# Step orders of their own for the filling and the two emptying segments of a software pipeline, and VectorE making half of the sine products in the last one

**Profiler page.** One profiled execution on the slowest core, in us unless ns is written; L12 is line 12 of the kernel. 1 busy time (PEld: TensorE's weight loads), 2 busy tenths in 40 slices (PEclk: granted clock), 3 DMA queues, 4 the chain that ended last, 5 costly groups with the idle time before them and its releaser, 6 DMA issues.

```text
span 2524.0 us, 49969 instructions
## 1 busy us (share of the span) xinstructions
PE 1853.8 (73%) x19185; PEld 1133.2 (45%) x19185; DVE 1595.8 (63%) x2771; ACT 1388.5 (55%) x1959; POOL 681.1 (27%) x836
## 2 busy tenths in 40 slices
PE   4637577878787787878687787878687775676555
PEld 2324334545455454535455354535455344443434
DVE  5446657586766857586766857586766853564333
ACT  3516466657575655657475655667475653464333
POOL 1100014142332414142322414142322414232331
PEclk8869798989899998989898998989898997788878
DMA  4000000000000000000000000000000000000000
GB/s 118 1 5 1 1 5 1 2 1 2 10 2 1 1 11 2 2 1 2 10 2 1 1 11 2 2 1 2 11 2 1 1 5 1 1 1 5 1 1 5
DMA packets 20875, 14.77 MB, mean 6 GB/s; under 512 B 6819, under 2 KB 19469, under 8 KB 20621
## 3 DMA queue, kind: packets, MB, share of 16 engines
q1 hardware_dynamic: 20621, 11.32, 1.6%
HBM read 9.21 MB, written 2.10 MB: 4 GB/s over the span
## 4 chain that ended last, share of the span: by engine, by line
PE 49%; DVE 22%; issue 9%; ACT 9%; DVEq 7%; ACTq 2%; POOL 1%; POOLq 1%; DMA 0%; SPq 0%
PE ring L1085 11%; PE ring L1162 7%; DVE neg_max L904 6%; PE ring L1370 4%; ACT fbig L591 4%; PE ring L1293 3%; PE ring L1147 3%; DVEq L996 3%; PE ring L1334 3%; PE ring L1296 3%; PE ring L1350 3%; PE ring L1136 3%; DVE lneg L1009 2%; DVE bbig L998 2%; PE ring L1251 2%
## 5 line engine op out<-in xcount | busy, mean ns | idle before, releaser
L591 ACT ACTIVATE fbig<-ring 128x1024 f32<-128x1024 f32 (+2 forms) x640 | 684.4, 1114 | 170.7 <-PE ring L1085 81.7
L904 DVE TENSOR_REDUCE neg_max<-ring 128x2 f32<-128x1024 f32 x512 | 606.4, 1218 | 200.0 <-PE ring L1126 119.2
L547 POOL TENSOR_TENSOR lrn<-lss,neg_half 128x16 f32<-128x16 f32 x64 | 196.2, 3066 | 454.7 <-DVE lss L989 450.0
L591 ACT ACTIVATE bbig<-ring 128x1024 f32<-128x1024 f32 x192 | 190.0, 1025 | 185.4 <-PE ring L1085 121.0
L1136 PE MATMUL ring<-fbig 59*128 59x512 bf16 (+1 forms) x1024 | 210.5, 428 | 89.9 <-ACT fbig L591 54.6
L1085 PE MATMUL ring<-ident,bbig 128*128 128x128 f32 x585 | 121.5, 372 | 201.3 <-DVE bbig L998 173.3
L1162 PE MATMUL ring<-fbig,v_all 128*32 128x256 f32 x4096 | 253.6, 389 | 9.4 <-ACT fbig L591 7.4
L1147 PE MATMUL ring<-fbig 59*128 59x512 bf16 (+1 forms) x1024 | 195.3, 399 | 63.1 <-DVE neg_max L904 28.7
L591 ACT ACTIVATE lprob<-ring,lneg 128x128 f32<-128x128 f32 x512 | 139.0, 383 | 162.9 <-DVE lneg L1009 162.8
L551 POOL TENSOR_TENSOR bbig<-bbig,rot_s 128x256 f32<-128x256 f32 x256 | 199.9, 811 | 0.0
L493 POOL TENSOR_TENSOR rstd<-mv,neg_half 128x4 f32<-128x4 f32 x48 | 54.8, 1142 | 532.4 <-DVE mv L802 532.4
(11 more groups left out here) (163 smaller groups left out, 3462.2 us busy)
## 6 DMA issues: line engine op xcount, KB each, us to landing
x_next<-in_x SPq DMA_DIRECT2D x8, 256.0 KB, 3.7
out<-yb SPq DMA_DIRECT2D x8, 256.0 KB, 2.8
wl_qkv<-in_wl_qkv SPq DMA_DIRECT2D x1, 1536.0 KB
w<-in_w SPq DMA_DIRECT2D x1, 682.0 KB
rot_c<-in_rot_c SPq DMA_DIRECT2D x2, 256.0 KB
rot_s<-in_rot_s SPq DMA_DIRECT2D x2, 256.0 KB
wl_o<-in_wl_o SPq DMA_DIRECT2D x2, 256.0 KB
fbig<-in_alibi_b SPq DMA_DIRECT2D x1, 256.0 KB, 5.6
```

Of the source, the lines that this page charges most:

```text
L547: G.tensor_tensor(lrn[:, t, :], lss[:, t, :], neg_half[:, 0:16], ALU.pow).then_inc(lrn_ready, 1)
L591: return nc.scalar.activation(dst, src, func, **k)
L904: release(V.tensor_reduce(neg_max[:, g, t, 2 * pr:2 * pr + 2], take(a, "s1", *i)[:].rearrange("p (m s) -> p m s", m=2), op=ALU.max, axis=A ...
```

**Old kernel.**

| | us |
|---|---|
| time, median of 3 runs | 2535.13 (2530.96 to 2535.36) |
| the profiled execution, its own time | 2525.76 |
| its span in the profile | 2524.0 |
| busy: TensorE / VectorE / ScalarE / GpSimd | 1853.8 / 1595.8 / 1388.5 / 681.1 |

**Computes.**

```python
x = L0_attn_x                                                   # (8, 512, 128)
x = _layernorm(x + _L0_attn_ref(x, ...))                        # attention 0, 16 heads of 8
x = _layernorm(x + _L0_ffn_ref(x, ...))                         # fp4-quantised gated FFN
x = _layernorm(x + _L1_attn_ref(x, ...))                        # attention 1, 16 heads of 8
x = _layernorm(x + _L1_ffn_ref(x, ...))                         # the "back": two of the layers below

def _layer(x, wqkv, qs, ksc, wo, lg, lb, w1, b1, w2, b2):       # 8 heads of 64, window of 64
    h = shift_token(x)
    q, k, v = jnp.split(h @ wqkv, 3, axis=-1)                   # then to_heads
    q = l2norm(q) * qs
    k = l2norm(k) * ksc
    q, k = rotary_xpos(q, k)        # q * cos * scale + rotate_half(q) * sin * scale; k likewise, / scale
    o = local_attention(q, k, v)
    x = x + o @ wo
    h = shift_token(x)
    ...                                                         # layer norm, w1, gelu gate, w2
    return x
```

**Patch.** SECOND and NEXT get strings of their own, LAST another string, and steps of absent streams are no longer passed through. Full turns keep their string. In all segments with a back, VectorE's `max` on the sums of squares, which releases GpSimd, is moved ahead of the cosine products, with a drain before it. In LAST alone, VectorE makes two of the four sine products of each tile (the first half of the head dimension), and GpSimd the other two. A drain follows the copy to `xb`.

```diff
-LAST_ORDER = ("2222222222322233222333232333334333344444444222222232222332233233233333433334444444444")
+SECOND_ORDER = ("0000000000000000000000000000000000000000000000000000000000000000000000000000000000000000000000000000"
+         "0011000001000101110000000000000001000000010010000000001000001000010000010000000000001010000000000000"
+         "00")
+NEXT_ORDER = ("2022020022002020000223003203202333320020330330003043003030003000444000004000444004002000220000000222"
+         "232220032032233000320302033330000340003030000030300000400004040004004440444")
+LAST_ORDER = ("2222222322232322333322333334333344444444222222232223232223233333234333334444444444")
...
-        SECOND = Segment(interleaved([ATT[0] + ATT[1], FFN] + NO_BACK, ORDER), FIRST.after(1))
+        SECOND = Segment(interleaved([ATT[0] + ATT[1], FFN], SECOND_ORDER), FIRST.after(1))
         BOTH = Segment(interleaved([ATT[0] + ATT[1], FFN] + BACK, ORDER), SECOND.after(1))
-        NEXT = Segment(interleaved([absent(ATT[0]) + ATT[1], absent(FFN)] + BACK, ORDER), BOTH.after(seqs - 2))
+        NEXT = Segment(interleaved([ATT[1], []] + BACK, NEXT_ORDER), BOTH.after(seqs - 2))
         LAST = Segment(interleaved([[], []] + BACK, LAST_ORDER), NEXT.after(1))
...
-                    for half in range(2):
+                    for half in range(1 if seg is LAST else 0, 2):
                         for side in range(2):
                             G.tensor_tensor(
                                 lsq[:, t % 2, side, :, 32 * half:32 * half + 32],
...
                     V.tensor_copy(xb[:], x[:])
+                    dve.drain()
...
                         V.tensor_reduce(lss[:, t, :], lsq[:, t % 2].rearrange("p s h d -> p (s h) d"), op=ALU.add, axis=AX)
+                        dve.drain()
+                        V.tensor_scalar(lss[:, t, :], lss[:, t, :], 1e-24, None, ALU.max).then_inc(lss_ready, 1)
                         for side in range(2):
                             V.tensor_tensor(lrs[:, t % 2, side], lqk[:, t % 2, side],
                                             rot_c[:, l, t, side, :].unsqueeze(1).broadcast_to([P, LH, LD]), ALU.mult)
+                        if seg is LAST:
+                            for side in range(2):
+                                V.tensor_tensor(lsq[:, t % 2, side, :, 0:32], lqk[:, t % 2, side, :, 32:64],
+                                                rot_s[:, l, t, side, 0:32].unsqueeze(1).broadcast_to([P, LH, 32]), ALU.mult)
                         dve.drain()
-                        V.tensor_scalar(lss[:, t, :], lss[:, t, :], 1e-24, None, ALU.max).then_inc(lss_ready, 1)
```

More of the change, by code:

```diff
@@ L62 @@
          "200030300200000030000002003100030103300034303000300300041400004001000410040040404404")
-LAST_ORDER = ("2222222322233222333232333334333344444444222222232222332233233233333433334444444444")
+SECOND_ORDER = ("0000000000000000000000000000000000000000000000000000000000000000000000000000000000000000000000000000"
[3 more added lines that the diff above has]
+         "232220032032233000320302033330000340003030000030300000400004040004004440444")
+LAST_ORDER = ("2222222322232322333322333334333344444444222222232223232223333233334333334444444444")
 LOCAL_FRONT = [("qk", 0), ("qk", 1), ("ro", 0), ("rT", 0), ("v", 0), ("qk", 2), ("ro", 1), ("rT", 1), ("qk", 3), ("ro", 2), ("rT", 2),
@@ L125, in interleaved @@
     assert len(order) == sum(len(s) for s in streams)
-    return [(step[0], step[2]) for step in order if step is not None]
-def absent(steps):
-    return [None] * len(steps)
+    return [(step[0], step[2]) for step in order]
 class Segment:
@@ L210, in build @@
         BACK = [head_steps(), local_steps(), foot_steps()]
-        NO_BACK = [absent(s) for s in BACK]
         WEIGHTS = weight_steps()
         FIRST = Segment(interleaved([ATT[0], FFN, [], [], [], WEIGHTS], FIRST_ORDER), [1] + [0] * (RING - 1) + [1])
-        SECOND = Segment(interleaved([ATT[0] + ATT[1], FFN] + NO_BACK, ORDER), FIRST.after(1))
+        SECOND = Segment(interleaved([ATT[0] + ATT[1], FFN], SECOND_ORDER), FIRST.after(1))
         BOTH = Segment(interleaved([ATT[0] + ATT[1], FFN] + BACK, ORDER), SECOND.after(1))
-        NEXT = Segment(interleaved([absent(ATT[0]) + ATT[1], absent(FFN)] + BACK, ORDER), BOTH.after(seqs - 2))
+        NEXT = Segment(interleaved([ATT[1], []] + BACK, NEXT_ORDER), BOTH.after(seqs - 2))
         LAST = Segment(interleaved([[], []] + BACK, LAST_ORDER), NEXT.after(1))
@@ L220, in build @@
         assert place(("l", 0, "xT")) < place((1, "xT")) and place((0, "norm")) < place((1, "xT")) < place(("f", "q1", 0))
+        place = SECOND.order.index
+        assert place((0, "norm")) < place((1, "xT")) < place(("f", "q1", 0))
+        place = NEXT.order.index
+        assert place(("l", 0, "xT")) < place((1, "xT"))
         ident = sb("ident", [P, P])
```

**Estimate beforehand.** Waits, not engine time, were taken to set the length where the pipeline fills and drains. Gains of 18 + 3 + 4 + 1 = 26 us gave 2509 us, range 2492 to 2526 us.

**Effect.** The edit saved 0.64% of the run time.

| | before | after |
|---|---|---|
| time, median (us) | 2533.05 (2529.66 to 2535.36) | 2516.22 (2511.01 to 2522.43) |
| ratio after / before | | 0.9936, 95% interval 0.9909 to 0.9963 |
| profiled execution, own time | 2525.76 | 2522.43 |

The kernel is faster by 0.64%, about 16 us. The profiled execution of after happens to be the slowest of its four, and that of before was faster than each of its four timed runs, so the difference of the two spans, 3.4 us, understates the change; what each stage does is still plain.

The account below looks back on a forecast made before the run.

Parts of the forecast that it names:

- the large term: Emptying segment with the last attention 1: spreading it over both layers of the back saves 18 us, at most about 28.
- the three small ones: Gains of 3 us in LAST, 4 us in SECOND and 1 us over six full turns.
- The segment with the last attention 1: NEXT: attention 1 spread over both layers of the back; at most about 28 us can go, 18 estimated.
- The last segment: LAST: GpSimd's earlier start and fewer products, mostly given back by VectorE's extra products, with the new order gain 3 us.
- The step that failed: LAST, first tile of each layer: GpSimd starts about 1.3 us earlier and makes two products fewer, saving 2.7 us a layer.
- The other term: LAST, three other tiles a layer: two more products on VectorE's chain cost under 0.7 us a tile.
- The full turns: Six full turns: earlier release mostly hidden behind attention work, added drains cost about as much; 1 us gained.
- The second filling segment: SECOND, lasting 195 us with TensorE busy 132.91: only the placing of the FFN's steps changes, 4 us gained.

**Why the prediction was right in direction and range and wrong in three of its terms.**

**The main cause.** The kernel gains because the last attention 1 is spread over both layers of the back in the emptying segment. With that order alone it takes 2505.99 us in place of 2531.14, ratio 0.9893, 25 us less by the medians and 27 by the ratio. The rest of the change gives about 11 us of this back, so that 16 remain. In the traces the whole change is 14.0 us longer than this order alone: 7.5 in the last segment, 3.7 in the five full turns from the first store on, 2.3 in the first emptying segment and 0.5 ahead of the first store. By single parts, each a ratio to the kernel before on the same chip, times 2531 us ("early max" is the `max` that releases GpSimd, moved ahead of VectorE's cosine products, with its drain):

| part, put alone into the kernel before | ratio (95% interval) | us |
|---|---|---|
| order of the first emptying segment | 0.9893 (0.9874 to 0.9911) | -27.1 |
| early max in all segments | 1.0029 (1.0016 to 1.0042) | +7.3 |
| what the change does in the last segment | 1.0031 (1.0020 to 1.0041) | +7.8 |
| order of the second filling segment | 0.9992 (0.9982 to 1.0001) | -2.0 |
| early max in the last segment, counted twice (217.5 less 215.1 us) | | -2.4 |
| sum | | -16.4 |
| the whole change, measured | 0.9936 (0.9909 to 0.9963) | -16.2 |

The agreement of the two last rows to 0.2 us is chance. The rows are uncertain by 2 to 5 us each, the one of the second filling segment isn't told from nothing, and from the medians in place of the ratios the parts sum to -12.5 us against -16.8.

**The total, 26 us off, was too much by 10**, and 2509 us was forecast where 2516.22 came. The direction and the range, 2492 to 2526, held, in part by luck: the large term was forecast 9 us too small, and the three small ones together about 19 us too high.

**The segment with the last attention 1: mechanism right, size too small (18 us forecast; 25 measured in it and 2 behind it).** The prediction read that the first layer of the back ran alone for 107 us and that the second, with attention 1 beside it, took 27 us longer than a lone one. This was the right reading. In the old order the two layers took 106.1 and 133.3 us; spread, they take 103.9 and 110.5. With all of attention 1 moved beside the first layer instead, they take 134.4 and 99.7, so it isn't enough to fill the idle first layer: 45 us of TensorE's and 50 us of VectorE's work (102.00 less 56.69, and 86.41 less 36.61, the burdened layer's busy time less the lone one's) can be laid into the waits of two layers but not into those of one. The prediction held at most 28 us possible and took 18, as attention steps would still hold up the back's chain. That doubt was too large by 7 us: the segment went from 239.4 to 214.4 us. Another 2.3 us came in the last segment's start, of which the sum had nothing. About 7 us of the gain fit the handover from one segment to the next, for they came also with all of attention 1 beside the first layer, 5.3 in this segment and 1.6 in the last. In the old order the norm of attention 1 came last and TensorE idled 4.37 us for it; then TensorE's granted clock was 0.56 in the 9.1 us from there (1.0 is 2.4 GHz, and 1.2 GHz the lower level), and eight projections took 6.32 us. With attention 1 spread there is no such wait, the granted clock is 1.00 in the first 6.2 us, and the eight take 3.67 us. The same two stretches in the windows view, before and with the new order alone:

```profile
core 0: us, PE busy (x) PEld busy (x) DVE busy (x) ACT busy (x) POOL busy (x), PEclk, DMA share, GB/s
2308.90:2318.00 9.10, 7.41 (x12) 3.11 (x12) 2.09 (x6) 3.35 (x6) 0.00 (x0) 0.56 0.11 32
```

```profile
2293.80:2300.00 6.20, 4.25 (x14) 1.78 (x12) 4.35 (x16) 3.32 (x5) 1.01 (x1) 1.00 0.00 1
```

**The last segment: wrong side (3 us gained forecast, 8 lost measured).** The step that failed is 2.7 us for tile 0 of each layer, for GpSimd's earlier start and its two products fewer. It was worked out as if GpSimd alone stood between the sum of squares and the addition. But VectorE does the sum of squares and the products of tile 1 before the addition for tile 0; while GpSimd was slower this was hidden, and when GpSimd became faster it was the limit. GpSimd's last product for tile 0 ended 8.43 us after the start of the sum of squares before and 6.64 with the change (four products had taken 2.75 us, the two left took 1.84), but VectorE came to the addition only at 7.96. The stretch from that sum of squares to the end of the scaling shrank by 0.55 us (11.04 to 10.49). The other term was under 0.7 us for each of three more tiles a layer, which leaves 1.2 us of gain from two layers; the 3 us forecast hold nearly 2 more for the new order, which no row of the kernel before gave. In the first layer two of these stretches, from one tile's sum of squares to the end of the scaling of the tile before it, grew by 1.22 and 1.23 us (the two sine products 0.75, the scaling 0.36 longer, the rest the drain), the third did not. The first layer lost 3.4 us from its first sum of squares to its last addition (95.99 to 99.39 us): VectorE's stretches explain 1.9 of them (1.22 + 1.23 less 0.55), and three groups of TensorE's projections 1.3 (2.02 to 2.30, 2.76 to 3.62 and 3.13 to 3.32 us), at an unchanged count. Ahead of the second of these TensorE had waited 6.91 us before and 8.13 with the change, and its granted clock was 0.70 in the first case and 0.50 in the second, while the four projections ran. The whole segment lost 7.5 us in the trace (213.9 to 221.4); the second layer's share was not taken apart. With its new order alone it took 213.7 us, so the order by itself costs nothing and gains nothing. With the early max alone it lost 2.4 us (215.1 to 217.5), so that about 5 are left for the sine products on VectorE.

**The full turns: wrong side (1 us gained forecast, a loss measured).** With the max moved ahead of the cosine products a full turn took 284.9 us in place of 283.2, and the kernel 7 us more. The prediction held the added drain for the price and the earlier release for the gain. With the drain alone, and GpSimd released as late as before, a turn took 283.3 us. So it is the earlier release that costs: GpSimd's power and sine products then fall into the time in which VectorE makes products itself. GpSimd's busy time in a turn rose from 84.23 to 90.42 us for the same 103 instructions, and VectorE's cosine products from 688 to 761 ns, against the drain alone. How this makes a turn longer is left open, since one of the six turns had the longer instructions and still took 283.3 us. The Trainium skill, in "SBUF — State Buffer", section "Who interferes with whom", states that a VectorE instruction with two inputs in SBUF contends with a GpSimd instruction that reads SBUF, for a shared port pair. The trace agrees: VectorE's two-input products stretch to 1.15 and 1.12 us from 0.60 in the last segment, beside GpSimd's sine products, and GpSimd's from 757 to 1290 ns, while the sum of squares, a reduction with one input, keeps 1.22 us throughout. Beside GpSimd's power, which has 16 elements a partition, VectorE's cosine products of tile 0 keep 0.59 and 0.62 us, and the power grows from 2.90 to 3.21. No run here took the port itself as its subject, so what is shown is that the drain costs a turn nothing and that the overlap lengthens instructions of both engines.

**The second filling segment: not shown (4 us forecast).** Its order alone gave 0.9992 (0.9982 to 1.0001). The profile gave no ground for the term, which rested on the idle share of the segment and not on a wait that the new order would end.

**What to carry to other kernels.**

When a pipeline empties, the streams that are left should be laid out anew: leaving out the missing steps of the steady order bunched the remaining attention into one half here, and spreading it took 25 us off that segment's 239. Before work is taken from a helper engine to shorten a chain, look at what the main engine does in program order during the wait, because that work becomes the limit; and see whether the two engines lengthen each other once they overlap. Undo each part of a change that brings a gain: here small parts took back about 11 of 27 us. With the first emptying segment's order alone the kernel was 10 us faster than with the whole change (ratios to the kernel before 0.9893, 0.9874 to 0.9911, and 0.9936, 0.9909 to 0.9963; the two intervals just touch).

**What was not expected of the hardware.**

An added drain on VectorE, behind the sum of squares, makes the next instruction start 1.30 us after that sum began in place of 1.14. It left full turns alone (283.3 us) but shortened the second half of the segment with the last attention 1 from 133.3 to 129.4 us; the first half went from 106.1 to 107.1. TensorE's granted clock in that half was 0.92 in place of 0.86, and its busy time for practically the same matmuls (1031 and 1030) 96.12 in place of 102.62 us. The half came out as 133.3 us at 0.86 in three profiles without the drain, and as 130.1 us at 0.92 with the early max, which has the drain too. With the early max the first half took 109.5 us, so nothing was gained there in sum (239.6 us against 239.4). Why so small a shift keeps the clock up was not found.
